# Gathering 27 of 392 tiles row by row on SyncE and ScalarE in a graph network kernel

## The diff under test

In phase 0 the last tile of 13 groups, in phase 2 the last tile of 14 groups is no longer gathered by POOL but by 128 direct DMAs of one row (192 bytes) each, from an address in a register: nine and ten of these tiles by SyncE, four and four by ScalarE, 12 rows in each group's turn. The ids are transposed on TensorE and multiplied by 192 on VectorE once, at the start. SyncE no longer waits for the centring before it loads edge features. A gather of phases 0 and 2 now waits for the group 16 places earlier, phase 2 starts with 14 groups ahead, and in both phases the gathers are dealt out so that the last ten adds that have any before them have two each.

```diff
-IN_FLIGHT = 8
+IN_FLIGHT, AGG_SLOTS = 16, 8
-AHEAD1, AHEAD3 = 14, 12
+AHEAD1, AHEAD3 = 14, 14
+ROW_TILE, ROW_BYTES = GT - 1, 4 * D
+SP_GROUPS = {0: (6, 11, 16, 21, 26, 31, 36, 41, 46), 2: (3, 8, 12, 17, 22, 26, 31, 36, 40, 44)}
+ACT_GROUPS = {0: (12, 23, 34, 45), 2: (13, 24, 35, 46)}
+SP_ROWS, ACT_ROWS = 16, 12
...
+        def pool_tiles(phase, g):
+            return GT - ((phase, g) in rows_gathered)
...
+        def gather_rows(eng, engine, phase, g, first, count):
+            q, i = 2 * g + phase // 2, g * GT + ROW_TILE
+            row = cat[:, i, to_dst if phase else to_src].bitcast(mybir.dt.uint8)
+            _, starts = nc.values_load_multi_w_load_instructions(
+                row_at[q:q + 1, first:first + count], engines=[engine],
+                skip_runtime_bounds_check_because="a node's id times a row's bytes: both tables have a row for every id")
+            for p, start in enumerate(starts, first):
+                eng.dma_start(row[p:p + 1, :], table_bytes[phase][bass.ds(start, ROW_BYTES)].rearrange("(a d) -> a d", a=1))\
+                    .then_inc(rows_gathered[phase, g], 16)
...
 # SyncE
-            for g in range(NG):
-                wait(sp, centred, g)
-                sp.dma_start(cat[:, tiles_of(g), 2 * D:], ea[:, tiles_of(g), :]).then_inc(ea_loaded, 16)
+            def load_ea(count):
+                for g in itertools.islice(loads_of_ea, count):
+                    sp.dma_start(cat[:, tiles_of(g), 2 * D:], ea[:, tiles_of(g), :]).then_inc(ea_loaded, 16)
+            def gather_tile(phase, g):
+                for first in range(0, P, SP_ROWS):
+                    gather_rows(sp, mybir.EngineType.SP, phase, g, first, SP_ROWS)
+                    if phase == 0:
+                        load_ea(1)
+            sp.wait_ge(row_at_ready, 1)
+            for g in SP_GROUPS[0]:
+                gather_tile(0, g)
+            load_ea(NG)
...
+            wait_dense_stored(sp, x1_stored)
+            for g in SP_GROUPS[2]:
+                gather_tile(2, g)
...
 # GpSimd
-                    wait(pool, centred, seq - IN_FLIGHT + 1)
+                    wait(pool, centred, seq - (AGG_SLOTS if phase == 1 else IN_FLIGHT) + 1)
...
-                    upto = min(NT, ahead * GT + (NT - ahead * GT) * (g + 1) // (NG - 2))
-                    for i in range(done, upto):
+                mine = [g * GT + t for g in range(NG) for t in range(pool_tiles(phase, g))]
+                last_add, slow = NG - 3 - phase // 2, 10
+                by_slow = len(mine) - 2 * slow
...
+                    if g <= last_add - slow:
+                        upto = first + (by_slow - first) * (g + 1) // (last_add - slow + 1)
+                    else:
+                        upto = len(mine) - 2 * max(0, last_add - g)
+                    for i in mine[done:upto]:
...
 # VectorE, before the phases
+            nc.vector.tensor_copy(row_cols[:, :, :], ids_all[:, :, :, ROW_TILE]).then_inc(row_cols_ready, 1)
+            dve.wait_ge(row_cols_turned, 1)
+            nc.vector.tensor_scalar(row_at[:, :], ps_hid[0:2 * NG, 0:P], float(ROW_BYTES), None, ALU.mult).then_inc(row_at_ready, 1)
...
+                if divmod(seq, NG) in rows_gathered:
+                    dve.wait_ge(rows_gathered[divmod(seq, NG)], 16 * P)
...
 # ScalarE
+            def some_rows(phase, g):
+                k, n = divmod(g, -(-P // ACT_ROWS))
+                if k < len(ACT_GROUPS[phase]):
+                    first = n * ACT_ROWS
+                    gather_rows(act, mybir.EngineType.Activation, phase, ACT_GROUPS[phase][k], first, min(ACT_ROWS, P - first))
...
             for g in range(NG):
+                some_rows(0, g)
                 sums(g, ps_sum[g % 2])
                 totals(g)
...
                 square(seq)
                 root(seq)
+                some_rows(2, g)
                 act.wait_ge(transposed, g + 1)
```

More of the change, by code:

```diff
@@ L1 @@
+import itertools
 import concourse.bass as bass
@@ L71, in gnn_kernel @@
         row_all = sb("row_all", [P, NT], i32)
+        row_cols = sb("row_cols", [P, NG, 2])
+        row_at = sb("row_at", [2 * NG, P], i32)
         lines_i = sb("lines_i", [NG, GE], i32)
@@ L81, in gnn_kernel @@
         dense = work[:, 0:DENSE_SLOTS * 2 * CHUNK * D].rearrange("p (s k n) -> p s k n", s=DENSE_SLOTS, k=2)
-        agg_src = sb("agg_src", [P, IN_FLIGHT, GT, D])
+        agg_src = sb("agg_src", [P, AGG_SLOTS, GT, D])
         total = sb("total", [P, GT])
@@ L108, in gnn_kernel @@
         bias_filled, filled, out_spare_filled = sem("bias_filled"), sem("filled"), sem("out_spare_filled")
+        row_cols_ready, row_cols_turned, row_at_ready = sem("row_cols_ready"), sem("row_cols_turned"), sem("row_at_ready")
+        rows_gathered = {(phase, g): sem(f"rows_gathered{phase}_{g}") for by in (SP_GROUPS, ACT_GROUPS) for phase in by for g in by[phase]}
         step = sem("step")
@@ L131, in wait_dense_stored, with gathered_until @@
                 eng.wait_ge(stored[s], 16 * len(range(s, NC, DENSE_SLOTS)))
+        def pool_tiles(phase, g):
+            return GT - ((phase, g) in rows_gathered)
+        def gathered_until(seq):
+            return 16 * sum(pool_tiles(*divmod(q, NG)) for q in range(seq % IN_FLIGHT, seq + 1, IN_FLIGHT))
+        table_bytes = {0: x.rearrange("n d -> (n d)").bitcast(mybir.dt.uint8), 2: x1.rearrange("n d -> (n d)").bitcast(mybir.dt.uint8)}
+        def gather_rows(eng, engine, phase, g, first, count):
[7 more added lines that the diff above has]
+                    .then_inc(rows_gathered[phase, g], 16)
         dense_at = [1 + c * (NG - 3) // NC for c in range(NC)]
@@ L152, in _ @@
             sp.dma_start(b1_sb[:, :], b1.rearrange("(h a) -> h a", a=1)).then_inc(consts_loaded, 16)
-            for g in range(NG):
-                wait(sp, centred, g)
-                sp.dma_start(cat[:, tiles_of(g), 2 * D:], ea[:, tiles_of(g), :]).then_inc(ea_loaded, 16)
+            loads_of_ea = iter(range(NG))
+            def load_ea(count):
[10 more added lines that the diff above has]
+            load_ea(NG)
             def load(c):
@@ L192, in gather_agg @@
             def gather_agg(i):
-                gather(1, i, agg, agg_src[:, i // GT % IN_FLIGHT, i % GT, :], 0)
+                gather(1, i, agg, agg_src[:, i // GT % AGG_SLOTS, i % GT, :], 0)
             def gather_x1(i):
@@ L203, in add, with interleaved @@
                                             tot_all[:, i, :], None, compute_op=ALU.add).then_inc(added, 16)
-            def interleaved(gather_tile, ahead, to, added, base, first_add):
-                done = ahead * GT
-                for i in range(done):
+            def interleaved(phase, gather_tile, ahead, to, added, base, first_add):
+                mine = [g * GT + t for g in range(NG) for t in range(pool_tiles(phase, g))]
+                first = done = ahead * GT
+                last_add, slow = NG - 3 - phase // 2, 10
+                by_slow = len(mine) - 2 * slow
+                for i in mine[:first]:
                     gather_tile(i)
@@ L221, in agg_filled @@
                 pool.wait_ge(row_ready, 1)
-            interleaved(gather_x, AHEAD1, agg, added1, 0, agg_filled)
+            interleaved(0, gather_x, AHEAD1, agg, added1, 0, agg_filled)
             pool.wait_ge(added1, 16 * NT)
@@ L231, in out_begun @@
                 wait_dense_stored(pool, out_stored)
-            interleaved(gather_x1, AHEAD3, out, added2, NG, out_begun)
+            interleaved(2, gather_x1, AHEAD3, out, added2, NG, out_begun)
+            pool.wait_ge(added2, 16 * NT)
         @block.vector
@@ L259, in _ @@
             nc.vector.tensor_scalar(ident[:, :], count[:, 0:P], place[:, :], None, ALU.is_equal).then_inc(consts_ready, 1)
+            dve.wait_ge(ids_loaded, 16)
+            nc.vector.tensor_copy(row_cols[:, :, :], ids_all[:, :, :, ROW_TILE]).then_inc(row_cols_ready, 1)
+            dve.wait_ge(row_cols_turned, 1)
+            nc.vector.tensor_scalar(row_at[:, :], ps_hid[0:2 * NG, 0:P], float(ROW_BYTES), None, ALU.mult).then_inc(row_at_ready, 1)
             dve.wait_ge(lines_loaded, 16)
@@ L264, in _ @@
                        nc.vector.tensor_scalar(earlier[t][:, :], count[:, 0:(t + 1) * P], float(-t * P), place[:, :], ALU.add, ALU.is_lt))
-            dve.wait_ge(ids_loaded, 16)
             passed(nc.vector.tensor_copy(dst_col[:, :].rearrange("p (g t) -> p g t", t=GT), ids_all[:, :, 1, :]))
@@ L271, in wait_gathered @@
             def wait_gathered(seq):
-                dve.wait_ge(gathered[seq % IN_FLIGHT], 16 * GT * (seq // IN_FLIGHT + 1))
+                dve.wait_ge(gathered[seq % IN_FLIGHT], gathered_until(seq))
+                if divmod(seq, NG) in rows_gathered:
+                    dve.wait_ge(rows_gathered[divmod(seq, NG)], 16 * P)
             def centre(seq, rows):
@@ L326, in _ @@
                 if g < NG:
-                    rows = agg_src[:, g % IN_FLIGHT, :, :]
+                    rows = agg_src[:, g % AGG_SLOTS, :, :]
                     wait_gathered(seq)
```

(7 more changed lines are left out.)

## The program it belongs to

```python
# N=100000 nodes of 48 features, 25000 edges (src, dst), edge features of 32, all float32
h   = relu(layernorm(x))
x1  = x + relu(segment_sum(ew[:, None] * (h @ w)[src], dst) + b)
h1  = relu(layernorm(x1))
tmp = concatenate([h1[dst], h1[src], edge_attr_32], axis=1)
out = x1 + segment_sum(relu(tmp @ w1 + b1) @ w2 + b2, dst)
```

## Baseline

| | |
|---|---|
| median of three runs | 1508.5 us (1507.98 to 1511.06) |
| profiled execution, its own time | 1509.25 us |
| its span in the trace | 1507.1 us |
| POOL busy | 1184.0 us (79%) x984 |
| PE (TensorE) busy | 833.1 us (55%) x2254 |
| DVE (VectorE) busy | 675.7 us (45%) x1870 |
| ACT (ScalarE) busy | 272.7 us (18%) x674 |
| hardware DMA queue q1 | 47448 packets, 18.4% of 16 engines' span |
| software DMA queue q0 | 75264 packets, 19.2% |

### Profiler output for the unedited kernel

The page is one execution under the profiler, slowest core; times in us unless marked ns, Lnnn a source line. Parts: engine busy times, 40 slices in busy tenths (PEclk is TensorE's granted clock), DMA queues, the critical chain, the costliest instruction groups (busy, mean ns, idle before and its releaser), DMA issues.

```text
span 1507.1 us, 9050 instructions
## 1 busy us (share of the span) xinstructions
PE 833.1 (55%) x2254; PEld 310.6 (21%) x2254; DVE 675.7 (45%) x1870; ACT 272.7 (18%) x674; POOL 1184.0 (79%) x984
## 2 busy tenths in 40 slices
PE   4777764655454645100000059889886766676764
PEld 1222221211111211000000023333332322222221
DVE  6767754354434353155555654444442332232231
ACT  1111111101001101022222312222221211121111
POOL 7788888888888888677777777888888888888875
PEclk9878886767667766655555558888887776786767
DMA  9722222222222222489999821222222222222221
GB/s 346 236 23 25 22 21 21 19 21 21 19 20 21 19 21 19 123 299 340 376 342 349 312 56 20 15 16 16 16 16 16 16 15 15 16 15 16 16 13 11
DMA packets 122764, 125.04 MB, mean 83 GB/s; under 512 B 94695, under 2 KB 104743, under 8 KB 122712
## 3 DMA queue, kind: packets, MB, share of 16 engines
q0 software_dynamic: 75264, 24.15, 19.2%
q1 hardware_dynamic: 47448, 100.31, 18.4%
HBM read 56.75 MB, written 67.63 MB: 83 GB/s over the span
## 4 chain that ended last, share of the span: by engine, by line
POOL 56%; DMA 17%; issue 17%; PE 7%; DVE 2%; ACT 1%; POOLq 0%; DVEq 0%
POOL out_rows L202 16%; POOL agg L202 16%; POOL cat L186 14%; POOL agg_src L186 11%; DMA out_rows<-work,row_all 8%; DMA agg<-work,row_all 7%; PE bank L451 4%; DMA agg_src<-agg,ids_all 1%; PE bank L445 1%; DVE work L293 1%; PE bank L466 1%; DMA cat<-x,ids_all 0%; DMA cat<-in_x,ids_all 0%; PE bank L503 0%; DVE var L281 0%
## 5 line engine op out<-in xcount | busy, mean ns | idle before, releaser
L451 PE MATMUL bank<-work,wh 128*48 128x512 f32 x392 | 263.8, 836 | 247.8 <-DVE wh L288 247.8
L202 POOL DMA_INDIRECT out_rows<-work,row_all x196 | 307.6, 1570 | 69.5 <-issue 58.2
L202 POOL DMA_INDIRECT agg<-work,row_all x196 | 307.2, 1568 | 63.8 <-issue 58.8
L293 DVE TENSOR_SCALAR work<-bank,dst_col 128x512 f32<-128x512 f32 x392 | 266.7, 743 | 105.0 <-PE bank L451 105.0
L445 PE MATMUL bank<-lines,ident 49*128 49x512 f32 x196 | 113.9, 664 | 259.1 <-DVE work L321 250.4
L451 PE MATMUL bank<-work,msg 128*48 128x512 f32 x392 | 249.1, 795 | 0.9 <-DVE msg L347 0.9
L186 POOL DMA_INDIRECT cat<-in_x,ids_all x196 | 192.1, 980 | 62.5 <-issue 49.4
L275 DVE TENSOR_REDUCE total<-cat 128x4 f32<-128x192 f32 x98 | 34.2, 349 | 454.3 <-DMA cat<-x,ids_all 231.2
L186 POOL DMA_INDIRECT cat<-x,ids_all x196 | 190.4, 972 | 59.7 <-issue 47.5
L186 POOL DMA_INDIRECT agg_src<-agg,ids_all x196 | 186.3, 951 | 61.2 <-issue 59.1
L381 ACT ACTIVATE sumT<-bank 48x512 f32<-48x512 f32 x98 | 57.8, 590 | 529.5 <-PE bank L451 529.5
(11 more groups left out here) (42 smaller groups left out, 627.0 us busy)
## 6 DMA issues: line engine op xcount, KB each, us to landing
agg<-bias_rows SPq DMA_DIRECT2D x28, 672.0 KB, 12.5
work<-in_x SPq DMA_DIRECT2D x28, 672.0 KB, 7.6
work<-agg SPq DMA_DIRECT2D x28, 672.0 KB, 8.8
x<-work SPq DMA_DIRECT2D x28, 672.0 KB, 4.6
out_rows<-work SPq DMA_DIRECT2D x28, 672.0 KB, 5.7
cat<-in_x,ids_all POOLq DMA_INDIRECT x196, 2.5
cat<-in_ea SPq DMA_DIRECT2D x49, 64.0 KB, 2.1
agg<-work,row_all POOLq DMA_INDIRECT x196, 3.1
```

The costliest lines, as they stand in the source:

```text
L202: pool.indirect_dma_start(to, bass.IndirectOffsetOnAxis(ap=row_all[:, i:i + 1], axis=0), tot_all[:, i, :], None, compute_op=ALU.add).then_ ...
L293: last = nc.vector.tensor_scalar(same[:, g % 2, t, :], ps_dst[g % 2][:, :], dst_col[:, g * GT + t:g * GT + t + 1], None, ALU.is_equal)
L451: last = nc.tensor.matmul(bank[0:D, :], left[:, g % 2, t, :], same[:, g % 2, t, :], start=t == 0, stop=t == GT - 1)
```

## Forecast, written ahead of the run

The prediction took POOL, issuing gathers and adds back to back, to bound phases 0 and 2. 1508.5 - 34 (27 gathers) - 4 (end waits) = about 1471 us; it predicted 1472 us, 8 times in 10 between 1462 and 1503 us.

## On the chip

The kernel now needs 2.2% less time.

The kernel after the change takes 1475.99 us (median of four runs, 1474.77 to 1476.73), against 1508.86 us for the kernel before, measured beside it: ratio 0.9779, 95% interval 0.9762 to 0.9796, or 32.9 us less. The profiled execution took 1476.38 us, its span is 1474.5 us.

A forecast was written before the change was run, and what follows sets the result against it.

The forecast's parts named there:

- 34 us for 27 of them: POOL in phases 0 and 2: 27 gathers fewer at 1.27 us each save 34 us, all on the path.
- The step that the other queues have room for the work: SyncE and ScalarE: SyncE's rows take 512 us inside phase 2's 600 us or so; ScalarE's fit narrowly.
- 0.4 us a row on SyncE: SyncE's queue: a row with its register load takes 0.4 us, 51 us a tile, 512 us for phase 2's ten.
- 4.8 us for ScalarE's 12 rows of a group: ScalarE: 12 rows take 4.8 us a group, fitting narrowly between its root's end at 942.6 and the sums at 949.16 us.
- The step on the end of phase 2: POOL's last adds: waits for totals go, one more landing wait of some 2.3 us comes, about 4 us less.
- one more wait for a landing: POOL at the end of phase 2: one added wait of some 2.3 us, within the 4 us saving.
- these two terms, 34 and 4 us: Whole kernel: 34 us from 27 gathers off POOL plus 4 us from waits at the end, subtracted from 1508.5 us.
- rows of 0.42 to 0.45 us: SyncE: rows this long come late in phase 2 only; they account for the upper part of the 1462 to 1503 range.
- The strongest way to a slower end: SyncE rows at 0.55 us or more: ten tiles take 700 us, SyncE limits phases 0 and 2, about 1590 us; slower: 0.19.

## Review

### Why the prediction was right, and the terms that it missed

The time lay in the range, 1475.99 us against a forecast of 1472 us (1462 to 1503). The forecast gain was 38 us, the measured gain 32.9 us.

The main cause is the 27 gathers that GpSimd no longer issues. GpSimd works back to back in phases 0 and 2, and there each gather costs its descriptor work of 0.97 to 0.98 us and a step of 0.3 us to the next instruction. The forecast was 34 us for 27 of them, all on the path; the two gather groups shrank by 16.5 and 17.4 us, 33.9 us together. With the rows given back to GpSimd and all the rest of the change kept, the kernel took 1510.44 us beside 1510.07 us for the kernel before: without the rows, the queue depth, the lead, the new deal of the gathers and the early edge-feature loads come to nothing together. The Trainium skill, in "Trainium Kernel Development and Optimization", section Key Constraints, says that DMAs from SyncE, ScalarE and GpSimd share the same 16 DMA engines, and that issuing from several only saves the sequencer's issue time. This case's trace agrees with the second point: in the long stretches of phases 0 and 2 the DMA engines were 27 and 23% busy before the change and 28 and 24% after it, and what was saved is GpSimd's time to issue.

The step that the other queues have room for the work held. The forecast took 0.4 us a row on SyncE; it measured 0.41 us, and at the end SyncE waited 83 us for the last adds, its ten tiles of phase 2 long issued. The forecast took 4.8 us for ScalarE's 12 rows of a group, inside a gap while TensorE sums; they took 4.85 us in the group looked at, and GpSimd never waited for a total in phase 2. In phase 0, which the forecast did not add up, SyncE had nothing to spare: five times a group's totals were ready only within the 0.3 us step before GpSimd's add, and the chain that ended last runs through SyncE's row gathers for 18% of the span.

The step on the end of phase 2 held in kind: the waits for totals went and waits for landings came, and together they fell from 11.3 to 7.3 us, the 4 us that were forecast. That the size fits is in part luck. The forecast expected one more wait for a landing, and two came (7.3 us in three, after 2.3 us in one); and of the 9.0 us of waits for totals it had shown only 0.69 and 3.98 us, which less one landing of 2.3 us make 2.4 us and not 4. With the gathers dealt evenly again, 7.3 us of waits for totals came back; the kernel took 1478.69 us, which its noise does not separate from 1475.99 us.

What the forecast had wrong is that these two terms, 34 and 4 us, were all. It left out the wait for the last adds that the change gives GpSimd at its end, though it is GpSimd's last line in the full diff, of which the printed one is a cut. From the end of the last add's descriptor work to the end of the span the kernel needs 8.9 us, before it needed 6.2 us. Without that wait the stretch was 7.3 us, so in the traces 1.6 us are its price (the times, 1474.84 and 1475.99 us, do not separate the two). That GpSimd's closing steps now start only when the last add has landed would explain it; no trace shows these steps. Two things that runs changed hold no part of the other 1.1 us: unused semaphores (the kernel before with 38 more of them ended after 6.2 us as ever) and the moved rows (with none moved the stretch was 9.2 us). Which part of the change holds them was not found. Another 1.8 us were lost in the adds of phase 0, half of it longer descriptor work (308.1 against 307.2 us), half in waits; with no tile moved these adds were back at 371.1 us, against 372.8 us after and 371.0 us before the change. The 2.7 and 1.8 us make up most of the 5 us by which the gain fell short of the forecast.

The forecast gave no price at all to the 16 groups in flight, and this is its real gap, though it cost nothing in the number. It expected rows of 0.42 to 0.45 us to come late, and in phase 2 only. At 0.41 us SyncE's tiles were late in both phases: VectorE waited for all 19, up to 19.6 us. The depth of 16 groups keeps that off GpSimd. With 8 groups in flight and everything else as in the change, GpSimd waited 68.7 us for centring and the kernel took 1542.08 us, 2.1% more than before the change. The page before could not show this directly, since GpSimd's waits for centring were 0.9 us there; the late tiles are what turn the depth into a limit. The strongest way to a slower end was sought in a row that costs SyncE 0.55 us or more; a much nearer one was a tile that comes late in a queue 8 groups deep.

### What to carry to other kernels

Where one engine's issuing of DMAs bounds a kernel, an issue moved to an idle queue can save its busy time and its step to the next instruction, here 33.9 / 27 = 1.26 us for a gather, even if the other queue needs 128 small DMAs and 53 us for it, as SyncE did. Before moving work to a slower queue, ask who waits for the oldest item: the depth must cover the lateness, and that price is read from the time at which the slow queue delivers, not from today's waits. Look where the chain that ended last now runs: here it touches SyncE in phase 0, so a longer row or more tiles there may cost time at once, which no run tried. Add up what a change puts behind the last instruction too; there nothing hides it.

### What the runs showed of the hardware that was not expected

While the fills of agg (28 stores of 672 KB) were in flight, ScalarE's first two turns of 12 rows took 12.69 and 12.84 us in its issue queue, against 3.92 us for the third at 61 us. During both turns the 16 DMA engines were fully busy (a mean share of 1.02), during the third turn 27%. So the issuing of 192-byte rows on one engine slowed down while another engine's large stores filled the DMA engines. That the stores were the reason is a reading of the traces, since no run took them away; the kernel with 8 groups in flight shows the same (12.43, 12.76, then 3.80 us). ScalarE issues these rows before it copies a group's sums, and VectorE fell behind: it began the third group at 40.67 us in place of 30.79 us and the fourth at 61.06 us in place of 38.49 us. The lead of the gathers and 16 groups in flight absorbed it. Once the fills were done, 12 rows took 3.8 to 4.3 us in phase 0 as in phase 2.
